# Counting one of three search candidates on ScalarE, with the first expert's low parts and some identity products moved around the search

**Profiler page.** One profiled execution on the slowest core, in us unless ns is written; L12 is line 12 of the kernel. 1 busy time (PEld: TensorE's weight loads), 2 busy tenths in 40 slices (PEclk: granted clock), 3 DMA queues, 4 the chain that ended last, 5 costly groups with the idle time before them and its releaser, 6 DMA issues.

```text
span 733.2 us, 16445 instructions
## 1 busy us (share of the span) xinstructions
PE 668.1 (91%) x5015; PEld 559.3 (76%) x5015; DVE 578.3 (79%) x1577; ACT 492.1 (67%) x1004; POOL 345.7 (47%) x382
## 2 busy tenths in 40 slices
PE   6899999999999999999999999831599999999992
PEld 6667877877877878778778777720489999999992
DVE  7878888888888888888888877468678898888851
ACT  2679888988989989989889899830033454243520
POOL 1644564554654654645646544330043446644433
PEclk8999999999999999999999999965599999999996
DMA  7310050110110101101100000041014446654422
GB/s 209 104 35 1 29 162 14 36 43 16 33 31 27 33 20 39 33 19 33 40 13 6 19 13 8 14 152 46 0 51 140 91 105 162 158 148 105 86 26 25
DMA packets 29863, 42.61 MB, mean 58 GB/s; under 512 B 3472, under 2 KB 23760, under 8 KB 29712
## 3 DMA queue, kind: packets, MB, share of 16 engines
q1 hardware_dynamic: 24192, 34.78, 15.6%
q0 software_dynamic: 5632, 7.34, 6.3%
HBM read 34.78 MB, written 7.34 MB: 57 GB/s over the span
## 4 chain that ended last, share of the span: by engine, by line
PE 84%; DVE 7%; issue 3%; POOL 1%; DMA 1%; ACT 1%; SPq 0%; DVEq 0%; POOLq 0%; ACTq 0%
PE bankK L407 22%; PE bankV L407 21%; PE bankS L407 10%; PE bankO L1895 7%; PE bankP L1879 7%; PE bankS L1869 7%; PE bankT L1845 4%; DVE hit L1596 2%; PE bankT L1800 2%; PE bankT L1854 1%; DMA lat_w<-in_L_xattn_ln_l_b_dram 1%; PE bankO L2138 1%; DVE cand L1604 1%; PE bankT L1927 1%; PE bankP L2148 0%
## 5 line engine op out<-in xcount | busy, mean ns | idle before, releaser
L520 POOL TENSOR_TENSOR rnorm<-ss_max,minus_half 122x8 f32<-122x8 f32 (+1 forms) x80 | 134.9, 1686 | 6.7
L1094 ACT ACTIVATE hid<-bankS,b1T 128x448 f32<-128x448 f32 x64 | 40.7, 636 | 96.7 <-PE bankS L407 95.1
L407 PE MATMUL bankV<-even 128*122 128x512 f32 x384 | 105.2, 410 | 0.0
L407 PE MATMUL bankK<-even 128*122 128x512 f32 x366 | 99.5, 407 | 1.1 <-DVE even L1292 0.7
L1225 DVE CUSTOM_DVE_ANT_0 prob<-bankS,nm 112x488 f32<-112x488 f32 x128 | 82.4, 662 | 18.1 <-PE bankS L1869 15.6
L628 POOL DMA_INDIRECT ex<-tokens_scratch,idx x32 | 42.6, 1332 | 107.5 <-issue 81.0
L764 ACT ACTIVATE prob<-prob,least 112x488 f32<-112x488 f32 x128 | 90.2, 707 | 1.1 <-DVE least L1225 0.9
L518 POOL TENSOR_SCALAR ss_max<-ss 122x8 f32<-122x8 f32 (+1 forms) x80 | 27.8, 347 | 133.8 <-DVE ss L1190 133.7
L771 ACT ACTIVATE prob<-prob,rden 112x488 f32<-112x488 f32 x128 | 84.1, 705 | 0.0
L407 PEld LDWEIGHTS bankK<-even 128*122 128x122 f32 x366 | 63.5, 184 | 22.5 <-issue 6.2
L778 ACT ACTIVATE pT<-bankP 122x448 f32<-122x448 f32 x128 | 69.4, 542 | 15.4 <-PE bankP L1879 13.3
(11 more groups left out here) (229 smaller groups left out, 1451.8 us busy)
## 6 DMA issues: line engine op xcount, KB each, us to landing
raw<-in_L_ffn_W_dram SPq DMA_DIRECT2D x16, 1024.0 KB, 5.8
ctx_in<-in_ctx_dram SPq DMA_DIRECT2D x16, 375.0 KB
x_in<-in_x_dram SPq DMA_DIRECT2D x16, 112.0 KB
x_res<-in_x_dram SPq DMA_DIRECT2D x16, 112.0 KB, 2.1
out_dram<-x SPq DMA_DIRECT2D x16, 112.0 KB, 1.9
tokens_scratch<-x SPq DMA_DIRECT2D x16, 112.0 KB, 1.9
raw<-in_L_xattn_Wkv_dram SPq DMA_DIRECT2D x2, 512.0 KB, 8.6
b_all<-in_L_ffn_b_dram SPq DMA_DIRECT2D x1, 896.0 KB, 5.3
```

The source lines that it names most:

```text
L407: mm = nc.tensor.matmul(out, lhs(a), rhs(b), start=first and n == 0, stop=last and n == 2)
L520: nc.gpsimd.tensor_tensor(rnorm[0:rows, m, :], ss_max[0:rows, m, :], minus_half[0:rows, 0:H], ALU.pow).then_inc(rn_done, 1)
```

**Timings so far.**

| what | before |
|---|---|
| median of the timed runs | 735.4 us |
| the profiled execution's own time | 735.01 us |
| span of its core | 733.2 us |
| PE busy, share of the span | 668.1 us, 91% |
| DVE busy | 578.3 us, 79% |
| ACT busy | 492.1 us, 67% |
| the 16 rounds of the search, first count to last candidates | 493.02 to 519.01 us |
| granted PE clock in 520 to 530, 530 to 540, 540 to 550 us | 0.50, 0.79, 1.00 |
| the sigmoid on ACT, 112x128 (f32) | 0.31 us |
| a table load of ACT | 1.28 us |
| end of ACT's exponential with a sum over the row: read of the sum | 0.19 us |
| PE without work before `project_out(c)`, `gate_logits(c)`, `transpose_x2(d)` | 1.33, 1.26, 1.48 us |
| the first gathers (four indirect transfers) issued, and first used by PE | 530.23 to 535.68, 537.38 us |
| DVE without work before the second `spread` | 1.96 us, to 531.74 |
| the next expert's weights asked for (1,024 KB each) | 489.54 and 490.06 us |

**Reference program.**

```python
def _L0_ffn_ref(x, Wg, W1, b1, W2, b2):
    b, l, h = x.shape                       # 16, 112, 256
    e = Wg.shape[1]                         # 8
    n = b * l                               # 1792
    k = min(max(int(n * C / e), 1), n)      # 448
    xt = x.reshape(n, h)
    S = jax.nn.sigmoid(xt @ Wg).T
    G, I = jax.lax.top_k(S, k)
    ex = xt[I]
    hid = jax.nn.gelu(jnp.einsum('ekh,ehf->ekf', ex, W1) + b1[:, None, :], approximate=False)
    out = (jnp.einsum('ekf,efh->ekh', hid, W2) + b2[:, None, :]) * G[..., None]
    new_x = jnp.zeros_like(xt).at[I.reshape(-1)].add(out.reshape(-1, h))
    return new_x.reshape(b, l, h)
...
x = x + jnp.tanh(g_xattn[0]) * _L0_xattn_ref(ctx_1024, _layernorm(x, axis=-1), ...)
x = x + jnp.tanh(g_ffn[0]) * _L0_ffn_ref(_layernorm(x, axis=-1), ...)
```

**Change tried.** In the search, DVE counts two candidates and ACT the third, by the sum of sign(value - candidate), shifted by half a unit so that no value falls on it; the candidate is held negated as the bias. PE waits for both engines before the sum, and the comparison becomes a scalar_tensor_tensor with a row of needed counts. The low part of the first expert's first weight is subtracted in two halves, both earlier in `finish`; that of its second weight moves behind the first gates. ACT makes the second half of the high part one place earlier. PE gets 6, 7 and 9 identity products in three places of `finish`.

```diff
+    def round_no(i):
+        return i + 1 + (1 if i >= BITS // 2 else 0)
...
             def first_high1(k):
                 wait_for(act, w1_in, 16)
-                last = nc.scalar.activation(even1[:, 0, k, :], raw1[:, k * FF:(k + 1) * FF], ACT.Copy)
-                if k == KD - 1:
-                    last.then_inc(w1_high, 1)
+                nc.scalar.activation(even1[:, 0, k, :], raw1[:, k * FF:(k + 1) * FF], ACT.Copy).then_inc(w1_high, 1)
...
                 first_high1(0)
                 empty_p(c, -1, 7)
+                first_high1(1)
                 high_o(c)
-                first_high1(1)
...
             nc.scalar.activation(sig[:, :], logits[:, :], ACT.Sigmoid).then_inc(sig_done, 1)
+            for i in range(BITS):
+                values = hi_f if i < BITS // 2 else lo_f
+                act.wait_ge(cand_done, round_no(i))
+                with nc.allow_low_precision(reason="sums of signs up to 112 are exact"):
+                    nc.scalar.activation(sign[:, :], values[:, :], ACT.Sign, bias=cand[:, TRIES - 1:TRIES],
+                                         accum_out=count[:, TRIES - 1:TRIES]).then_inc(signs_done, 1)
...
-                for n in range(TRIES):
+                for n in range(TRIES - 1):
                     nc.vector.memset(step[:, i, n:n + 1], unit)
                     nc.vector.memset(drop[:, i, n:n + 1], -0.75 * (n + 1) * unit)
+                nc.vector.memset(step[:, i, TRIES - 1:TRIES], -unit)
+                nc.vector.memset(drop[:, i, TRIES - 1:TRIES], 0.75 * TRIES * unit)
...
+            nc.vector.memset(needed[:, 0:TRIES - 1], float(CAP))
+            nc.vector.memset(needed[:, TRIES - 1:TRIES], float(2 * CAP - TOK))
...
-            def low_w1_first():
-                wait_for(dve, w1_high, 1)
-                nc.vector.tensor_tensor(even1[:, 1, :, :].rearrange("p k n -> p (k n)"), raw1[:, :],
-                                        even1[:, 0, :, :].rearrange("p k n -> p (k n)").bitcast(F32),
-                                        ALU.subtract).then_inc(w1_low, 1)
+            def low_w1_first(k):
+                wait_for(dve, w1_high, k + 1)
+                last = nc.vector.tensor_tensor(even1[:, 1, k, :], raw1[:, k * FF:(k + 1) * FF], even1[:, 0, k, :].bitcast(F32),
+                                               ALU.subtract)
+                if k == KD - 1:
+                    last.then_inc(w1_low, 1)
...
                 gate_stats(b)
                 gate_stats(c)
+                low_w1_first(0)
                 low_o(c)
                 gate_norm(b)
                 gate_norm(c)
+                low_w1_first(1)
                 out_stats(c)
                 out_rows(c)
                 gate_stats(d)
                 gate_norm(d)
-                low_w2_first()
-                low_w1_first()
...
-                for n in range(TRIES):
-                    last = nc.vector.memset(cand[:, n:n + 1], start + (n + 1) * SEARCH_UNITS[rounds[0]])
-                link(last)
+                unit = SEARCH_UNITS[rounds[0]]
+                for n in range(TRIES - 1):
+                    nc.vector.memset(cand[:, n:n + 1], start + (n + 1) * unit)
+                nc.vector.memset(cand[:, TRIES - 1:TRIES], 0.5 * SEARCH_UNITS[rounds[-1]] - start - TRIES * unit).then_inc(cand_done, 1)
                 for i in rounds:
+                    dve.wait_ge(cand_done, round_no(i))
                     with nc.allow_low_precision(reason="counts up to 112 are exact"):
-                        for n in range(TRIES):
+                        for n in range(TRIES - 1):
                             last = nc.vector.tensor_scalar(hit[:, n, :], values, cand[:, n:n + 1], None, ALU.is_ge,
                                                            ALU.add, accum_out=count[:, n:n + 1])
                         last.then_inc(counted, 1)
...
-                    link(nc.vector.tensor_scalar(reached[:, :], bankO[:, 0:TRIES], float(CAP), None, ALU.is_ge, ALU.add,
-                                                 accum_out=passed[:, :]))
-                    link(nc.vector.scalar_tensor_tensor(out=cand[:, :], in0=step[:, i, :], scalar=passed[:, :], in1=ahead[:, :],
-                                                        op0=ALU.mult, op1=ALU.add))
+                    link(nc.vector.scalar_tensor_tensor(out=reached[:, :], in0=bankO[:, 0:TRIES], scalar=0.0, in1=needed[:, :],
+                                                        op0=ALU.add, op1=ALU.is_ge, accum_out=passed[:, :]))
+                    nc.vector.scalar_tensor_tensor(out=cand[:, :], in0=step[:, i, :], scalar=passed[:, :], in1=ahead[:, :],
+                                                   op0=ALU.mult, op1=ALU.add).then_inc(cand_done, 1)
+                dve.wait_ge(cand_done, round_no(rounds[-1]) + 1)
...
             gates(0, 0)
+            low_w2_first()
             dve.wait_ge(first_sent, 1)
             spread(1, 2)
...
                 attend(c, -1, 1)
+                warm(6)
                 project_out(c)
                 transpose_x2(b)
                 gate_logits(b)
                 transpose_x2(c)
+                warm(7)
                 gate_logits(c)
+                warm(9)
                 transpose_x2(d)
                 gate_logits(d)
...
                 pe.wait_ge(counted, i + 1)
+                pe.wait_ge(signs_done, i + 1)
                 nc.tensor.matmul(bankO[:, 0:TRIES], same_e[:, :], count[:, :], start=True, stop=True).then_inc(totalled, 1)
```

More of the change, by code:

```diff
@@ L160, in flamingo_block_kernel @@
         same_e = sb("same_e", [P, P], BF16)
+        needed = sb("needed", [P, TRIES])
         before_e = sb("before_e", [P, P], BF16)
@@ L179, in flamingo_block_kernel @@
         drop = sb("drop", [P, BITS, TRIES])
+        sign = sb("sign", [P, S])
         ids_i = sb("ids_i", [S, B * E], I32)
@@ L360, in flamingo_block_kernel @@
         counted, totalled = sem("counted"), sem("totalled")
+        cand_done, signs_done = sem("cand_done"), sem("signs_done")
         eqT_full, eqT_copied, prefix_full = sem("eqT_full"), sem("eqT_copied"), sem("prefix_full")
@@ L1665, in low_w1 @@
             def low_w1(e, par):
-                wait_for(dve, w1_high, e + 1)
+                wait_for(dve, w1_high, e + KD)
                 nc.vector.tensor_tensor(w1[par][:, 1, :, :].rearrange("p k n -> p (k n)"), raw1[:, :],
```

**Outcome.** Change in run time: -0.51%.

The changed kernel takes 731.88 us in the median (four runs, 730.6 to 732.6) against 735.48 us for the kernel before; the ratio is 0.9949 with a 95% interval of 0.9936 to 0.9963. It is faster by about half a per cent. The profiled execution of the changed kernel took 732.6 us, with a span of 730.8 us (733.2 before).

What follows compares the result with a forecast made beforehand. Between attention and experts nothing overlaps the search, so DVE time shed there was taken to come off the end one for one: 2.0 + 3.0 - 0.5 = 4.5 us, so 730.9 us, between 729.2 and 733.0.

Steps and rivals of the forecast that it cites:

- The search: Search rounds: two DVE counts instead of three save 0.25 us, slower comparison returns 0.06; 0.19 us remain, 16 times, 3.0 us.
- The low parts: Ahead of the search: both subtractions leave DVE's path, first weight's halves cost at most 0.1 us; about 2.0 us gained.
- What comes back: Behind the gates: second remainder holds next weight transfer until about 530, into the first gathers PE awaits; 0.5 us lost.
- The identities: PE's groups of 6, 7, 9 need 1.3, 1.5, 2.0 us; final transpose maybe 0.5 us later, won back by gate products.
- the strongest way to a slower kernel: Clock falls all the same; 22 identities take 11 us against 4.1 us of gaps: 737.8 us; chance of slower 0.06.

**Why the prediction was right in its total and wrong in its terms.**

The kernel became faster by 3.6 us, from 735.48 to 731.88, where 4.5 us were forecast, with the right direction and inside the range. The main cause of the gain is the search: with the third count moved to ACT and nothing else changed, the stretch from the first count to the first token index took 31.68 instead of 35.68 us. The other parts nearly cancel: what DVE's two earlier subtractions of low parts won was lost again by moving the second of them behind the gates, which cost 3.8 us behind the search. With that one subtraction put back ahead of the search the kernel took 727.09 us (between the profiled executions of the two, a further 1.5 us is a fall of the clock ahead of the search).

- **The search, forecast 3.0 us.** The mechanism was right: each round waits for the one before, DVE's counts follow each other at 0.25 us, and ACT with 0.39 us and the read of its sum is done 0.1 us ahead of DVE's second count. The size was off: the new form of the comparison was charged 0.06 us a round, by the row of another instruction of that kind, but it took 0.16 us like the old one. So the whole 0.25 us remained in 16 rounds, 4.0 us when done alone and 3.64 in the changed kernel. In the latter the first step of the candidates ran at the same time as POOL's splitting of the scores and took 0.59 instead of 0.22 us.

- **The low parts, forecast 2.0 us.** The subtractions did lie on the path, and without them, with the identities in PE's waits, the way to the first step of the search is 2.2 us shorter where the clock holds (49.53 instead of 51.70 us, with the second subtraction in DVE's idle wait there); how much of it is the identities' was not measured. A further 1.1 us was missed: the integer steps ahead of the search no longer run beside POOL's work and take 2.59 instead of 3.72 us to the first count. In the changed kernel's profiled execution 1.5 us of this was lost to a fall of the clock in the last attention products, which took 3.01 instead of 1.75 us.

- **What comes back, forecast 0.5 us.** This is the step that failed: the move of the second subtraction was charged with the transfer that it delays, and at nothing for what DVE's own work does to POOL beside it. The cost was 3.6 us, and the named cause, the weight transfer, was the small one. With the transfer held back until the gathers were in, POOL still needed 2.92 instead of 1.31 us for its first gather: DVE's subtraction, two operands from SBUF, held it. With that subtraction back ahead of the search the gather took 1.31 us again, and with it made twice the next gather was held too. The kernel before had the price on show: at a later expert a gather that started inside such a subtraction took 2.42 us, the next one 1.00. The Trainium skill, in SBUF — State Buffer, section SBUF: two separate sides, describes a port pair shared by DVE and POOL as a lock: a DVE operation with two SBUF inputs, if it starts first, can hold it for the whole instruction against a POOL operation that reads SBUF. The trace agrees in kind: the gather, whose index lies in SBUF, started inside the subtraction and ended 1.17 us after it, and one that overlapped none took 1.31 us. Whether the two SBUF operands are what counts was not varied. The delay of the first tokens is about 1.5 us from the subtraction; what the transfer adds was 0.6 us in the changed kernel and nothing visible in another execution (10.27 us from index to first use with the transfer in place, 10.24 with it held). On top of it PE was left idle for 3.17 us, the clock fell to half, and the first expert ran at 1.2 GHz until 540 us: 1.4 us more than before. With 17 more identity products in that wait the clock stayed at full and the stretch from the gathered tokens to the end came back from 197.24 to 195.52 us.

- **Why not simply keep the order?** The prediction took the two subtractions together, 2.0 us for both. Once the first is gone, the second alone lasts 2.29 us and DVE has an idle wait of 2.13 us there. Put back in its old place it delays nothing. The move behind the gates bought nothing that the runs show, and cost 3.8 us.

- **The identities.** The prediction expected them to be about neutral and named as the strongest way to a slower kernel that the clock falls all the same around them. It did not fall there: from 480 to 488 us the clock was 1.00, where before it fell at 483. The groups of 6, 7 and 9 took 1.96, 1.74 and 2.25 us where 1.3, 1.5 and 2.0 were forecast; the first began while the clock was still at half from the attention products, and took 1.61 us where it was not. The last transposes started 0.4 us after their data was ready (0.06 before) and took 0.36 instead of 0.64 us, the last gate products 0.53 instead of 0.89, about as forecast. They seem to be worth more than that: without them the kernel took 733.85 us, with an interval that still touches that of the changed kernel, and after the fall in the attention products the clock came back only at 483 us instead of 479.

That the sum came out within 1.0 us of the measured median is partly luck. In the profiled execution, 0.7 us above that median, the search gave 0.6 us more than forecast, the way to it 0.2 us less, the cost behind it was 3.1 us higher, and 0.55 us came from the clock near the start of the kernel, where the change does nothing: 4.5 + 0.6 - 0.2 - 3.1 + 0.55 = 2.4 us, the difference of the spans.

**What to carry to other kernels.**

Ask of work that is moved off a critical path not only what it delayed there, but what stands beside it in its new place: a gather of POOL that starts inside a long DVE operation with two SBUF operands can lose nearly all that is left of that operation (here 1.61 us, with 1.75 us left of a subtraction of 2.29). When two pieces of work lie in one gap, move them one at a time; the gap left by the first may hold the second for nothing. A wait that is new on PE should be priced twice, once as the wait and once as the half clock that can follow it (here 2.1 us and about 1.4 to 1.7 us).

**What the runs showed of the hardware.**

- POOL needed 2.92 us for a gather during a DVE subtraction of two SBUF operands (128x2048, f32, 2.29 us) and 1.31 us without it: 2.91 or 2.92 us in all five traces with that overlap at the first expert. With two subtractions in a row the first gather ended between them and the second was held, 1.73 instead of 1.07 us.
- The small DVE steps ahead of the search took 0.56, 0.41 and 0.70 us beside POOL's splitting of the scores, and 0.23, 0.22 and 0.28 us without it.
- ACT's sign over 128x112 with a sum took 0.39 us and 0.19 us for reading the sum, which starts 0.1 us before the end of the first; the two together are done in 0.48 us, inside two counts of DVE.
- The PE clock fell in some executions and held in others at the same instructions: the last 32 attention products took 1.75 us in five of the eight profiled executions and 2.65, 3.01 and 3.02 us in three. What decides it was not settled.
- A weight transfer of 1,024 KB beside the gathers had landed 5.5 us after its issue in one execution and 6.3 us in another with the same instructions in this stretch, and PE had its first tokens 1.8 and 2.4 us after POOL's last gather.
